# Grouped experts of layer 1: scatter weighted results to token order instead of gathering and weighing them

**Profile.** How to read it: one execution, slowest core, us unless ns; L and a number is a source line. 1 busy time by engine, 2 the same in 40 slices (tenths; PEclk the granted TensorE clock), 3 DMA queues, 4 the chain that set the end, 5 groups by cost and what they waited for, 6 DMA issues and landing times. The chain is left out here.

```text
span 1874.8 us, 34147 instructions
## 1 busy us (share of the span) xinstructions
PE 1544.9 (82%) x12145; PEld 1064.3 (57%) x12146; DVE 1285.5 (69%) x2277; ACT 1058.4 (56%) x1931; POOL 848.5 (45%) x889
## 2 busy tenths in 40 slices
PE   5993888888887776756979999995589999878996
PEld 5762566566664444634657776652245444466885
DVE  8635888877888888876744447867862599574336
ACT  1355778788886666443534446664464577633442
POOL 1557756565568999257712226881600000024006
PEclk8996899999998889876989999997689999979998
DMA  5311011111100111267531114611661154021323
GB/s 161 96 60 46 23 54 43 47 54 31 48 23 26 31 30 27 83 222 186 105 62 59 58 58 74 102 34 63 145 99 57 29 68 56 11 103 48 103 69 89
DMA packets 153334, 130.55 MB, mean 70 GB/s; under 512 B 18929, under 2 KB 137864, under 8 KB 152914
## 3 DMA queue, kind: packets, MB, share of 16 engines
q1 hardware_dynamic: 140554, 104.54, 22.4%
q0 software_dynamic: 12544, 23.82, 4.7%
q10 hardware_dynamic: 72, 0.03, 0.0%
HBM read 77.08 MB, written 52.43 MB: 69 GB/s over the span
## 5 line engine op out<-in xcount | busy, mean ns | idle before, releaser
L746 POOL TENSOR_TENSOR xn_t<-xn_t,scan_du 128x512 f32<-128x512 f32 x256 | 320.8, 1271 | 155.5 <-ACT xn_t L893 103.7
L970 DVE TENSOR_TENSOR_SCAN xn_t<-banks,xn_t 128x512 f32<-128x512 f32 x256 | 311.6, 1217 | 78.2 <-ACT banks L883 42.4
L794 PE MATMUL banks<-scan_hc,ident 128*128 128x256 f32 x1024 | 296.4, 415 | 48.0 <-DVE scan_hc L976 47.9
L2433 ACT ACTIVATE att_pr<-banks 128x768 f32<-128x768 f32 (+1 forms) x256 | 234.3, 916 | 122.3 <-PE banks L2325 71.0
L883 ACT ACTIVATE banks<-delta,scan_exp_centre,a_neg 128x255 f32<-128x255 f32 x512 | 265.0, 559 | 13.5 <-DVE xn_t L970 12.9
L794 PEld LDWEIGHTS banks<-scan_hc,ident 128*128 128x128 f32 x1024 | 194.1, 207 | 109.8 <-DVE scan_hc L976 69.3
L976 DVE TENSOR_TENSOR scan_hc<-xn_t,banks 128x512 f32<-128x512 f32 x256 | 175.9, 687 | 33.8 <-PE banks L779 17.4
L2478 DVE TENSOR_REDUCE att_mb<-banks 128x4 f32<-128x1024 f32 x128 | 153.8, 1221 | 16.9 <-PE banks L2292 11.8
L2341 PE MATMUL banks<-att_pr,att_vx 128*32 128x256 f32 (+1 forms) x2048 | 153.5, 373 | 4.8 <-ACT att_ot L2438 3.3
L2474 DVE TENSOR_REDUCE att_mb<-banks 128x6 f32<-128x768 f32 x128 | 121.4, 955 | 37.7 <-PE banks L2299 34.4
L893 ACT COPY xn_t<-banks 128x512 f32<-128x512 f32 x128 | 74.5, 582 | 125.0 <-PE banks L770 100.9
(11 more groups left out here) (388 smaller groups left out, 3369.8 us busy)
## 6 DMA issues: line engine op xcount, KB each, us to landing
scan_ew<-f_packed SPq DMA_DIRECT2D x12, 578.0 KB
q_parts<-att_p_parts SPq DMA_DIRECT2D x16, 384.0 KB, 4.3
k_parts<-att_p_parts SPq DMA_DIRECT2D x16, 384.0 KB, 6.1
att_qs<-q_parts SPq DMA_DIRECT2D x64, 96.0 KB
att_ks<-k_parts SPq DMA_DIRECT2D x64, 96.0 KB
gau_ew<-f_packed SPq DMA_DIRECT2D x8, 578.0 KB, 3.9
disp<-zeros SPq DMA_DIRECT2D x1, 4608.0 KB, 16.0
att_xin<-disp SPq DMA_DIRECT2D x72, 64.0 KB, 1.8
```

Of the source, the lines that this page charges most:

```text
L746: nc.gpsimd.tensor_tensor(bu[:, i % RING], b_sb[:, q % 2], du[:, b % 2, c:c + 1, :].to_broadcast([P, 2, T]), ALU.mult).then_inc(s.bu_made, 1)
L794: ins = nc.tensor.matmul(bank(Y_BANK)[:, c, :], g.ident[:], hc[:, i % RING, n, :], start=False, stop=(i % (PAIRS * DC) == PAIRS * DC - 1 a ...
L970: v.tensor_tensor_scan(rows(h[:, i % 2]), g.ps[:, DA + i % RING, :], rows(bu[:, i % RING]), 0.0, ALU.mult, ALU.add).then_inc(s.scan_done, 1)
L2433: nc.scalar.activation(pr[:, i % RING], g.ps[:, at:at + 2, 0:W], ACT.Exp, scale=scale).then_inc(s.p_ready, 1)
```

**Timings so far.**

| what | value |
|---|---|
| time, median of 3 runs | 1881.77 us (1878.7 to 1882.12) |
| profiled execution, its own time | 1876.68 us |
| its span | 1874.8 us |
| granted TensorE clock, mean | 0.907 |
| PE busy | 1544.9 us (82%) |
| DVE busy | 1285.5 us (69%) |
| ACT busy | 1058.4 us (56%) |
| POOL busy | 848.5 us (45%) |
| expert stage of layer 1 | about 961 to 1134 us of the span |
| rest of the attention of layer 1 | about 1137 to 1269 us |
| wait of TensorE for the first token tile of the expert stage (L1306) | 8.9 us |
| waits of TensorE for keys (L2292), 840 to 952 us | 16.5 us |
| one scatter to `disp` (L2255), and from issue to landing | 1.01 us, 2.2 us |
| one store of an expert tile (L1415), and to landing | 0.54 us, 1.8 us |
| one gather (L2264) and one weighing (L2234), 64 of each | 1.06 us, 0.63 us |

**Computes.**

```python
    def _L1_ffn_ref(x, w1, w2, w3, new_w1, new_w2, new_w3, gate_weight, new_gate_weight, gate_bias):
        TOP_K = 2
        ROUTE_SCALE = 1.0
        EPS = 1e-20
        bs, slen, dim = x.shape
        x_flat = x.reshape(-1, dim)
        ew1 = jnp.concatenate([w1, new_w1], axis=0)
        ew2 = jnp.concatenate([w2, new_w2], axis=0)
        ew3 = jnp.concatenate([w3, new_w3], axis=0)
        gate = jnp.concatenate([gate_weight, new_gate_weight], axis=0)
        e_orig = w1.shape[0]
        e_tot = gate.shape[0]
        bias = jnp.concatenate([jnp.zeros((e_orig,), x.dtype), gate_bias])
        scores = jax.nn.sigmoid((x_flat @ gate.T + bias).astype(jnp.float32))
        top_scores, selected = jax.lax.top_k(scores, TOP_K)
        top_scores = top_scores / (jnp.sum(top_scores, axis=-1, keepdims=True) + EPS)
        top_scores = top_scores * ROUTE_SCALE
        onehot = jax.nn.one_hot(selected, e_tot, dtype=jnp.float32)
        cw = jnp.einsum('tk,tke->te', top_scores, onehot)
        out = jnp.zeros_like(x_flat)
        for e in range(e_tot):
            h = jax.nn.silu(x_flat @ ew1[e].T) * (x_flat @ ew3[e].T)
            out = out + cw[:, e:e + 1] * (h @ ew2[e].T)
        return out.reshape(bs, slen, dim)
...
    # layer 1, in reference()
    xn = _layernorm(x, axis=-1)
    x = x + _L1_attn_ref(xn, ...) + _L1_ffn_ref(xn, ...)
```

**Change tried.** A row of `disp` and of `xn_tok` becomes 130 words: 128 values, the number of the result row and the weight. POOL writes the two extra columns before the first and before the second half of the scatters, which now go in order of choice first and token tile second. `disp` is filled with blank rows whose number lies outside the results, so that scattering them writes nothing. `grouped` keeps eight token tiles in place of two, multiplies the results by the weight column as DVE copies them out, and POOL scatters them to `ybuf`, which now holds the first choices and then the second choices in token order. After the stage POOL loads the results in 16 plain DMAs of 256 KB, adds the two choices, and adds them to x; batches that the attention has still to give go first. DVE's sums are gone. The allocation of `xn_tok` changes for all layers.

```diff
+ROW, ID, WEIGHT, BLANKS = D + 2, D, D + 1, 4
+AHEAD1 = 8
...
+            nc.gpsimd.memset(g.blank[:], 0.0).then_inc(s.filled, 1)
+            pool.wait_ge(s.filled, 7)
+            nc.gpsimd.iota(g.blank[:, :, ID].bitcast(I32), pattern=[[0, BLANKS]], base=2 * N, channel_multiplier=0,
+                           allow_small_or_imprecise_dtypes=True).then_inc(s.consts, 1)
...
+def mark_rows(nc, g, marked, k, w):
+
+
+    nc.gpsimd.iota(g.xn_row[:, :, ID].bitcast(I32), pattern=[[P, NT]], base=k * N, channel_multiplier=1,
+                   allow_small_or_imprecise_dtypes=True).then_inc(marked, 1)
+    nc.gpsimd.tensor_copy(g.xn_row[:, :, WEIGHT], w).then_inc(marked, 1)
...
-                if disp is not None:
+                blanks = 1
+                if disp is not None and disp.shape[1] == ROW:
+                    view = disp.rearrange("(p r) d -> p r d", p=P)
+                    n = view.shape[1] // BLANKS * BLANKS
+                    sp.dma_start(view[:, 0:n].rearrange("p (a b) d -> p a (b d)", b=BLANKS), rows(g.blank[:])[
+                        :, None, :].to_broadcast([P, n // BLANKS, BLANKS * ROW])).then_inc(s.zeroed, 16)
+                    if n < view.shape[1]:
+                        blanks = 2
+                        sp.dma_start(view[:, n:].rearrange("p a d -> p (a d)"), rows(g.blank[:, 0:view.shape[1] - n])
+                                     ).then_inc(s.zeroed, 16)
+                elif disp is not None:
...
-    xin = sb("xin", [P, 2, D])
+    xin = sb("xin", [P, AHEAD1, ROW])
...
-    x_in, stored = (s.x_in0, s.x_in1), (s.stored0, s.stored1)
+    x_in = (s.x_in0, s.x_in1, s.x_in2, s.x_in3, s.x_in4, s.x_in5, s.x_in6, s.x_in7)
+    stored = (s.stored0, s.stored1)
 
     def load_tokens(sp, j):
-        sp.dma_start(xin[:, j % 2, :], disp[j * P:(j + 1) * P, :]).then_inc(x_in[j % 2], 16)
+        sp.dma_start(xin[:, j % AHEAD1, :], disp[j * P:(j + 1) * P, :]).then_inc(x_in[j % AHEAD1], 16)
 
     def first_tokens(sp):
         sp.wait_ge(r.scattered, 2 * NT * 16)
-        for j in range(2):
+        for j in range(AHEAD1):
             load_tokens(sp, j)
 
     def sync(sp):
-        for j in range(2, NJ):
-            sp.wait_ge(s.turned, j - 1)
+        for j in range(AHEAD1, NJ):
+            sp.wait_ge(stored[j % 2], ((j - AHEAD1) // 2 + 1) * 16)
             load_tokens(sp, j)
 
...
-            pe.wait_ge(x_in[j % 2], (j // 2 + 1) * 16)
+            pe.wait_ge(x_in[j % AHEAD1], (j // AHEAD1 + 1) * 16)
             if j >= 4:
                 pe.wait_ge(s.y_out, j - 3)
-            nc.tensor.transpose(g.ps[:, 4 * (j % 2), 0:P], xin[:, j % 2, :], g.ident[:]).then_inc(s.turned, 1)
+            nc.tensor.transpose(g.ps[:, 4 * (j % 2), 0:P], xin[:, j % AHEAD1, 0:D], g.ident[:]).then_inc(s.turned, 1)
...
             dve.wait_ge(s.y_ready, j + 1)
             if j >= 2:
                 dve.wait_ge(stored[p], j // 2 * 16)
-            nc.vector.tensor_copy(yo[:, p, :], g.ps[:, 4 * p, P:2 * P]).then_inc(s.y_out, 1)
+            nc.vector.tensor_scalar(yo[:, p, :], g.ps[:, 4 * p, P:2 * P], xin[:, j % AHEAD1, WEIGHT:WEIGHT + 1], None,
+                                    ALU.mult).then_inc(s.y_out, 1)
...
     def gpsimd(pool):
         for j in range(NJ):
             pool.wait_ge(s.y_out, j + 1)
-            pool.dma_start(ybuf[j * P:(j + 1) * P, :], yo[:, j % 2, :]).then_inc(stored[j % 2], 16)
+            pool.indirect_dma_start(ybuf, bass.IndirectOffsetOnAxis(ap=xin[:, j % AHEAD1, ID:ID + 1].bitcast(I32), axis=0),
+                                    yo[:, j % 2, :], None, bounds_check=2 * N - 1,
+                                    oob_is_err=False).then_inc(stored[j % 2], 16)
         for p in range(2):
             pool.wait_ge(stored[p], len(range(p, NJ, 2)) * 16)
...
-        disp = nc.dram_tensor("disp1", (TILES1 * P, D), F32, kind="Internal").ap()
-        ybuf = nc.dram_tensor("ybuf1", (TILES1 * P, D), F32, kind="Internal").ap()
+        disp = nc.dram_tensor("disp1", (TILES1 * P, ROW), F32, kind="Internal").ap()
+        ybuf = nc.dram_tensor("ybuf1", (2 * N, D), F32, kind="Internal").ap()
...
-    BEHIND = 3 * GRP
+    FIRST_GRP = MID // PAIRS // 2
...
-                def weigh_rows(n):
-                    i, k = divmod(n, 2)
-                    pool.wait_ge(gathered[i // GRP], 2 * GRP * 16)
-                    nc.gpsimd.tensor_scalar(gathered_rows[k][:, i, :], gathered_rows[k][:, i, :], r.w[:, k, i:i + 1],
-                                            None, ALU.mult).then_inc(s.weighed, 1)
+                def mark(k):
+                    if k:
+                        pool.wait_ge(r.scattered, k * NT * 16)
+                    mark_rows(nc, g, s.marked, k, r.w[:, k, :])
+                    pool.wait_ge(s.marked, 2 * k + 2)
+
+                def load_results(j):
+                    tiles = slice(j * GRP, (j + 1) * GRP)
+                    for k in range(2):
+                        pool.dma_start(result_rows[k][:, tiles, :], ybuf[k * N:(k + 1) * N, :].rearrange(
+                            "(t p) d -> p t d", p=P)[:, tiles, :]).then_inc(gathered[j], 16)
+
+                def add_results(n, j):
+                    pool.wait_ge(gathered[j], 32)
+                    halves = [slice(j * GRP + h * QT, j * GRP + (h + 1) * QT) for h in range(2)]
+                    for h, tiles in enumerate(halves):
+                        nc.gpsimd.tensor_tensor(result_rows[0][:, tiles, :], result_rows[0][:, tiles, :],
+                                                result_rows[1][:, tiles, :], ALU.add).then_inc(s.paired, 1)
+                    for h, tiles in enumerate(halves):
+                        pool.wait_ge(s.paired, 2 * n + h + 1)
+                        if j < FIRST_GRP:
+                            pool.wait_ge(s.out_done, 2 * j + h + 1)
+                        nc.gpsimd.tensor_tensor(g.x[:, tiles, :], g.x[:, tiles, :], result_rows[0][:, tiles, :],
+                                                ALU.add).then_inc(s.combined, 1)
 
...
-                    for i in range(NT):
-                        if 1 <= i < NCH:
-                            pool.wait_ge(s.p_low, i)
-                        elif NCH <= i < NCH + LEAD // 3:
-                            pool.wait_ge(s.m_taken, 3 * (i - NCH + 1))
-                        elif i >= NCH + LEAD // 3:
-                            pool.wait_ge(s.p_ready, 2 * (i - NCH - LEAD // 3) + 1)
-                        if i == NCH:
+                    for n in range(2 * NT):
+                        i, (k, tile) = n // 2, divmod(n, NT)
+                        if n % 2 == 0:
+                            if 1 <= i < NCH:
+                                pool.wait_ge(s.p_low, i)
+                            elif NCH <= i < NCH + LEAD // 3:
+                                pool.wait_ge(s.m_taken, 3 * (i - NCH + 1))
+                            elif i >= NCH + LEAD // 3:
+                                pool.wait_ge(s.p_ready, 2 * (i - NCH - LEAD // 3) + 1)
+                        if tile == 0:
+                            mark(k)
+                        if n == 2 * NCH:
                             pool.wait_ge(s.w_in, 64)
-                        for k in range(2):
-                            pool.indirect_dma_start(disp, bass.IndirectOffsetOnAxis(ap=r.scat_i[:, k, i:i + 1], axis=0),
-                                                    g.xn[:, i, :], None, bounds_check=disp.shape[0] - 1,
-                                                    oob_is_err=False).then_inc(r.scattered, 16)
-                            if NCH <= i < NCH + NT // 2:
-                                add_bias(2 * (i - NCH) + k)
+                        pool.indirect_dma_start(disp, bass.IndirectOffsetOnAxis(ap=r.scat_i[:, k, tile:tile + 1], axis=0),
+                                                g.xn_row[:, tile, :], None, bounds_check=disp.shape[0] - 1,
+                                                oob_is_err=False).then_inc(r.scattered, 16)
+                        if 2 * NCH <= n < 2 * NCH + NT:
+                            add_bias(n - 2 * NCH)
                     job.gpsimd(pool)
-                    for n in range(2 * NT):
-                        i, k = divmod(n, 2)
-                        pool.wait_ge(s.s_ready, fetch_step(n))
-                        pool.indirect_dma_start(gathered_rows[k][:, i, :], None, ybuf,
-                                                bass.IndirectOffsetOnAxis(ap=r.rows_i[:, k, i:i + 1], axis=0),
-                                                bounds_check=ybuf.shape[0] - 1,
-                                                oob_is_err=False).then_inc(gathered[i // GRP], 16)
-                        if n >= BEHIND:
-                            weigh_rows(n - BEHIND)
-                    for n in range(2 * NT - BEHIND, 2 * NT):
-                        weigh_rows(n)
+                    order = [*range(FIRST_GRP, NGRP), *range(FIRST_GRP)]
+                    for j in order:
+                        load_results(j)
```

(46 more changed lines are left out.)

**Predicted.** The prediction took TensorE to bound the kernel where the change acts. Its sum was 1881.8 - 2.1 - 1 + 0.5 = 1879.2 us, with the likeliest put at 1878.5 us given the spread of earlier times, range 1870 to 1887.

**Outcome.** The kernel now needs 0.85% more time.

The changed kernel takes 1894.74 us (median of 9 runs, 1889.48 to 1899.62) beside 1879.4 us (10 runs) for the kernel before: ratio 1.0085, 95% interval 1.0072 to 1.0098. It is 15.3 us slower. The two profiled executions lie 17.6 us apart (1894.25 and 1876.68 us), so differences read from the two traces add up to a little more than 15.3 us.

The account below looks back on a forecast made before the run.

Parts of the forecast that it names:

- The step that failed: Behind the expert stage: nearly all the work taken from POOL and DVE lies beside TensorE, idle only 3.4 us there.
- The credit: 1137 to 1260 us: of TensorE's 3.4 us idle time, 1 us is counted as saved.
- the new sums: Sums on POOL behind the expert stage: should be done tens of microseconds before the end of the layer.
- Expert stage: POOL's scatter of a tile's results and its landing, about 3.4 us, fit into 4.8 us until a buffer returns.
- The wait for the first tile: Start of expert stage: about 9 us stay, as the first tile still stands behind a batch's twelve loads.
- The two marks: Extra columns written by POOL: cost it about 1 us, hidden.
- Loading eight tiles ahead: Expert stage: eight token tiles loaded ahead remove no wait that recurs.
- Tail: End of the layer: the last four sums, 1267.61 to 1269.70 us, lie on the path; 2.1 us saved.
- The rival named for slower: Before expert stage: 520-byte rows cost DMA two pieces each, delaying key loads; adds 8 us, about 1887 us; slower 0.20.
- the sum had allowed 0.5 us: Before the expert stage: 0.5 us added for 1.6% larger transfers, where TensorE waited 16.5 us for keys.

**Why the prediction was wrong.**

The forecast was 1878.5 us and about 3 us saved, in a range of 1870 to 1887 us; the kernel took 1894.7 us and was 15.3 us slower than the kernel before (ratio 1.0085, 1.0072 to 1.0098).

**The main cause, which the prediction had no term for.** After the change POOL adds the results in one unbroken run of 32 sums of 0.64 us. DVE came to its copy of 128x16 floats between two SBUF tiles in the midst of that run and stood in it for 9.24 us, in place of 0.18; TensorE then waited 9.06 us for what DVE does next. From the attention's first product behind the expert stage to the next layer's norm the profile of the changed kernel is 14.7 us longer, and 8.9 us of that are this one copy. With the same sums, each held to its own attention step, the kernel took 1883.3 us, 1.5 us from the kernel before in the same runs (ratio 1.0007, 0.9985 to 1.0028); with 12 useless sums added to the run it took 1905.1 us, 23.2 us from it. The Trainium skill (SBUF — State Buffer, section "Who interferes with whom") says that a DVE copy in a 2-port mode, and a two-input DVE instruction with both inputs in SBUF, contend with POOL for a shared pair of ports, and that a reduction never does; the traces agree: with the copy written as a reduction it took 0.17 us, and 9.4 us stood at the subtraction of two SBUF tiles behind it. That the copy itself ran in such a mode isn't shown by itself.

**The step that failed.** The prediction took all of the moved work as lying beside TensorE, because TensorE was idle only 3.4 us there, and credited 1 us. That reading was right for the work that was removed: the gathers, weighings and sums had hidden behind TensorE. The credit came, too: TensorE's idle time from 1180 to 1260 us fell from 2.6 us to nothing, and a batch of the attention took 13.0 us in place of 13.3. It was wrong to carry the reading over to the work that was put in. POOL's busy time fell by 42.8 us, but its pattern changed, from weighings of 0.62 us, each followed by a pause of 0.17 us and a gather, to 20.4 us of sums without a gap. Beside the old pattern DVE's sums of two SBUF tiles took 0.68 us at most (0.42 in the middle) and its copy 0.45 us. The prediction said of the new sums only that they would be done tens of microseconds earlier, and put no price on them; they were done early, and being so dense is what cost.

**A second term missed: the loads.** The 16 plain loads were not priced at all. They filled the DMA engines (share 0.97 to 1.04 from 1145 to 1160 us), and an 8 KB load that TensorE needs in every batch took 6.5 us from its issue at 1147.0 us to the product at 1153.5; TensorE waited 3.1 us for it, and the granted clock fell to 0.54 in the next 5 us. With the loads spread as well as the sums the wait was gone and the kernel took 1880.4 us, level with the kernel before (ratio 0.9989, 0.9968 to 1.0010). The 3.0 us between this kernel and the one with the sums alone spread are of the right size, but their intervals overlap; in their profiles the time between DVE's two copies around that wait fell from 18.5 to 13.0 us, and it was 13.1 before the change. In the changed kernel the two costs don't simply add: DVE's copy ends with POOL's run, early or late as DVE comes to it. With the run made longer TensorE waited 7.9 us for that load, DVE came to the copy 6.4 us later, and the copy still ended with the run. Sums left dense with the loads spread were not run.

**The clock behind each hole.** TensorE ran at a granted clock of 1.00 from 1145 to 1150 us, ahead of the holes. Behind the 3.1 us wait it ran at 0.54 for 5 us, with 72 products in them against 106 in 5 us at 1.00. After the 9 us stop 1170 to 1175 us had 0.50 and the next 5 us 0.83, where the kernel before had 1.00. 0.50 is the lower of the two levels, 1.2 GHz in place of 2.4. So a hole costs more than its wait: with the 3.1 us wait DVE's two copies lay 5.8 us further apart than before the change. No run priced the clock by itself.

**Expert stage: mostly right.** The forecast was that the scatter of a tile's results and its landing, about 3.4 us, fit into the 4.8 us until a buffer is needed again. A scatter took 0.97 us and landed in 2.3 us, and for most tiles it fitted: DVE waited for stored results at five of the 72, 5.2 us in all (at two, 2.1 us, before), 2.06 us of it at the last tile (0.87 before). TensorE was idle 1.89 us in place of 0.58 when the attention resumed, and the granted clock was 0.87 in the next 8 us, where it had been 1.00; DVE came to its first copy 1.4 us later than before, counted from there. The wait for the first tile was forecast to stay at 9 us and was 10.0. The two marks took 0.9 us of POOL, as forecast (about 1 us). Loading eight tiles ahead had no wait to remove that recurs, as forecast. When attention resumed the changed kernel was 3.5 us behind; 2.1 us of that were there at the start of the stage, and 1.6 us already when layer 1 began (780.4 us in place of 778.8), where the change had touched only the row pitch of a tile. Layer 1 began at 780.8 to 782.7 us in the other four profiles with the new layout, so the same code differs by 2.3 us there from one execution to the next. No run took these few microseconds apart.

**Tail: right.** The last four sums of 2.1 us, which the forecast took off the end of the layer, are gone: the next layer starts 1.64 us after the last addition of an attention output.

**The rival named for slower: wrong.** Rows of 520 bytes were to delay the key loads ahead of the expert stage by 8 us. TensorE's waits for keys there were 16.9 us, 16.5 before (the sum had allowed 0.5 us), and 33.6 us over the whole program, 33.8 before.

**What to carry to other kernels.**

When work moves to POOL, its sum of busy time is not its price: look which DVE instructions of the critical engine's chain read or write SBUF on both sides while POOL works, and leave gaps in POOL's work, tied to the steps of the main loop, so that such an instruction waits for one POOL instruction and not for a run of them. One is still not free: with the sums spread TensorE waited 0.5 us in each of four batches behind a subtraction held by one sum. The same holds for loads: a few large ones are cheaper to issue (here 16 of 0.78 us in place of 64 gathers of 1.06 us), but a small load that the main loop needs then stands among them. An instruction whose longest time is fifty times its median is the line to look for first.

**What the runs showed of the hardware.**

- A DVE instruction held off by POOL was not let in between two POOL instructions. It waited through the sums that were left in the run, about 14 of 0.64 us in the first case (9.24 us for a copy; 9.37 us for a subtraction; 11.8 us for the copy with a longer run), each time to within 0.1 us of the run's end. With gaps of 0.5 us and more between the sums the longest was 0.73 us. The Trainium skill (SBUF — State Buffer, section "Who interferes with whom") words it as a block for the whole of the other's instruction; here it lasted for the whole run. In the profile each sum of the run begins before the one ahead of it has ended (a pair of 1.31 us every 1.28 us), so no moment without one is seen; why DVE isn't let in between is not shown further.
- Beside the same run, reductions from PSUM (0.96 us) and between SBUF tiles (0.17 to 0.21 us), and a product with one PSUM input (0.29 us), kept their times.
- The profile books such a stall as busy time of DVE, not as a wait: DVE's busy sum stayed at 1285 us though 13.9 us of its work had gone and only 4.3 us of new work, the multiplications, had come.
